# Moving one gate projection behind the inversion wait in a gated delta-rule layer kernel

## The edit

In `solve` of TensorE, the first piece of the gate projection of chunk 2 no longer stands ahead of the wait for the inverse; it is issued after `crossed(s, 1)`, ahead of the third v transpose. The second piece stays behind `crossed(s, 3)`. ScalarE reads both pieces in the order in which it did before; its loop is only written in another way.

```diff
             def solve(s):
 
-                gate_products(s, 2, 0)
                 pe.wait_ge(t32_step, s.val(T32_STEPS, T32_STEPS - 1))
                 for k in range(NCH + 3):
                     if k in (1, 3):
                         crossed(s, k)
-                    if k == 3:
-                        gate_products(s, 2, 1)
+                        gate_products(s, 2, k // 2)
                     if 1 <= k < NV - 2:
                         v_transposes(s, k + 1)
                     if k in (0, 2):
                         crossed(s, k)
...
                 silu(s, NBLK - 1)
-                gates(s, 2, 0)
                 for c in range(NCH):
-                    if c == 2:
-                        gates(s, 2, 1)
+                    if c in (0, 2):
+                        gates(s, 2, c // 2)
                     if c < NCH - 1:
                         v_tokens(s, c + 2)
```

## The program it belongs to

```python
x = L0_attn_hidden_states
xn = _layernorm(x, axis=-1)
x = x + attn(xn, ...) + ffn(xn, ...)

# attn: 6 heads, key width 64, value width 128
q = short_conv(hidden_states @ Wq, conv_wq)      # k and v alike; short_conv ends with silu
beta = sigmoid(hidden_states @ Wb)
g = -exp(A_log) * softplus(hidden_states @ Wa + dt_bias)
o = gated_delta_rule(q, k, v, g, beta)           # S = S*exp(g); S += k (v - k S) beta; o = q S
gate = (hidden_states @ Wg).reshape(b, t, NUM_HEADS, HEAD_V)
o = o * rsqrt(mean(o * o, -1, keepdims=True) + EPS) * norm_weight
o = o * silu(gate)
return o.reshape(b, t, VALUE_DIM) @ Wo

# ffn: three weight matrices rebuilt by a spline from control points
inter = silu(hidden_states @ gate_w.T) * (hidden_states @ up_w.T)
return inter @ down_w.T
```

## The kernel as it stood

| what | before |
|---|---|
| time, median of 3 executions | 833.77 us (829.15 to 843.95) |
| the profiled execution's own time | 843.95 us |
| its span | 842.1 us |
| TensorE matmul busy | 773.5 us (92%) |
| VectorE busy | 576.4 us (68%) |
| ScalarE busy | 475.8 us (56%) |
| GpSimd busy | 359.3 us (43%) |
| granted TensorE clock, mean | 0.959 |

### Its profile

The page is one execution under the profiler, slowest core; times in us unless marked ns, Lnnn a source line. Parts: engine busy times, 40 slices in busy tenths (PEclk is TensorE's granted clock), DMA queues, the critical chain, the costliest instruction groups (busy, mean ns, idle before and its releaser), DMA issues. The chain is left out here.

```text
span 842.1 us, 15481 instructions
## 1 busy us (share of the span) xinstructions
PE 773.5 (92%) x5688; PEld 457.1 (54%) x5688; DVE 576.4 (68%) x1411; ACT 475.8 (56%) x1090; POOL 359.3 (43%) x393
## 2 busy tenths in 40 slices
PE   2989698998989999989999998999699999999998
PEld 1455376656557656647675655765234444444443
DVE  5799957769986778984877995567865444454400
ACT  3768736656875765783765695568653333333200
POOL 5158886657883553793454685024330000000000
PEclk9999779999999999987999995999999999999999
DMA  7320131330012140003022001066852412222011
GB/s 209 134 88 17 50 65 44 101 82 23 14 49 80 30 151 26 1 12 111 11 102 76 26 0 36 6 214 156 198 182 70 138 50 74 77 63 63 38 51 37
DMA packets 51760, 62.20 MB, mean 74 GB/s; under 512 B 14023, under 2 KB 36924, under 8 KB 51686
## 3 DMA queue, kind: packets, MB, share of 16 engines
q1 hardware_dynamic: 45078, 44.45, 18.3%
q0 software_dynamic: 4224, 13.11, 5.1%
q10 hardware_dynamic: 2384, 3.67, 1.3%
HBM read 33.69 MB, written 19.73 MB: 63 GB/s over the span
## 5 line engine op out<-in xcount | busy, mean ns | idle before, releaser
L670 PE MATMUL bank<-x_parts,w 128*128 128x512 f16 x576 | 136.9, 384 | 1.8 <-DVE x_parts L1048 1.5
L2133 DVE TENSOR_TENSOR hh<-sg,pu 128x512 f32<-128x512 f32 x64 | 44.0, 687 | 90.1 <-ACT sg L2101 88.1
L670 PE MATMUL bank<-w,x_parts 128*128 128x384 f16 x384 | 84.4, 364 | 15.3 <-ACT V L1486 15.3
L670 PEld LDWEIGHTS bank<-x_parts,w 128*128 128x128 f16 x576 | 59.3, 106 | 63.8 <-issue 6.8
L2013 POOL DMA_DIRECT2D yr<-y_attn x16 | 8.8, 554 | 191.1 <-DMA out<-yr 191.0
L2101 ACT ACTIVATE sg<-pg 128x512 f32<-128x512 f32 x64 | 38.0, 593 | 65.3 <-PE pg L2048 65.3
L670 PEld LDWEIGHTS bank<-w,x_parts 128*128 128x128 f16 x384 | 40.3, 116 | 42.1 <-ACT V L1486 16.2
L1091 DVE SCALAR_TENSOR_TENSOR cv<-raw,taps,cv 128x512 f32<-128x512 f32 x72 | 57.3, 847 | 0.6
L1706 POOL TENSOR_TENSOR rn<-t,mhalf 128x6 f32<-128x6 f32 x16 | 22.8, 1423 | 75.6 <-DVE t L1277 75.6
L1189 DVE TENSOR_TENSOR bank<-bank,inv 128x60 f32<-128x60 f32 (+32 forms) x184 | 47.1, 285 | 2.2
L2061 PE MATMUL pd<-dw,it 128*128 128x512 f16 x128 | 48.5, 379 | 0.0
(11 more groups left out here) (308 smaller groups left out, 2063.6 us busy)
## 6 DMA issues: line engine op xcount, KB each, us to landing
xr<-in_x SPq DMA_DIRECT2D x16, 256.0 KB, 2.7
y_attn<-xr SPq DMA_DIRECT2D x16, 256.0 KB
down_rows<-inv SPq DMA_DIRECT2D x8, 512.0 KB
yr<-y_attn POOLq DMA_DIRECT2D x16, 256.0 KB, 2.9
out<-yr SPq DMA_DIRECT2D x16, 256.0 KB, 2.2
xb<-in_x SPq DMA_DIRECT2D x3, 1024.0 KB
xn_hi<-x_parts POOLq DMA_DIRECT2D x4, 512.0 KB
xn_lo<-x_parts POOLq DMA_DIRECT2D x4, 512.0 KB
```

Of the source, the lines that this page charges most:

```text
L670: ins = nc.tensor.matmul(out, a, b, start=first and i == 0, stop=last and i == 2)
L2133: v.tensor_tensor(hh[:, i % 2, :], sg[:, i % 2, :], pu[i % 2][:], ALU.mult).then_inc(h_ready, 1)
```

## On the chip

Run time went up by 0.53%.

| | before | changed |
|---|---|---|
| time, median of 13 executions each | 831.65 us (829.15 to 849.54) | 836.62 us (834.56 to 837.62) |
| ratio, 95% interval | | 1.0053 (1.0039 to 1.0066) |
| execution profiled | 843.95 us | 835.69 us |
| its span | 842.1 us | 833.8 us |
| granted TensorE clock, mean | 0.959 | 0.970 |

The change costs 0.53%, 4.4 us.

A forecast was written before the change was run, and what follows sets the result against it. TensorE was taken to bound the kernel where the change acts; added idle time of 4.02 + 1.08 + 0.10 + 0.10 = 5.3 us on its path went with a forecast of 838.5 us, range 830 to 846.

The forecast's parts named there:

- TensorE bounds the kernel there; time is lost where its path grows: In the solves, TensorE works almost without a gap (10.62 of 10.70 us, 17.45 of 18.00); only its idle time counts.
- Idle time grows by 4.02 us in the first stage, 1.08 in the second, 0.10 in the third and fourth, 5.3 in all: TensorE ahead of the inverse, four stages: idle until the inverse comes adds 5.3 us to the path, 0.6% of the time.
- In the first stage the 4.02 us of the piece fall behind the inverse and are lost: First stage: the piece had finished before the inverse, filling a wait for VectorE; moved behind it, it costs 4.02 us.
- The second stage costs 1.08 us: Second stage, ahead of the inverse: TensorE's idle time grows from 242.23 to 243.31 us, 1.08 us more.
- The third and fourth stage cost 0.10 us each: Fourth stage: idle time grows from 510.55 to 510.65 us, 0.10 us; the third was taken to be like it.
- The clock can move it either way: low through the second solve, or a piece that meets a higher clock: Low clock through the second solve: 3.9 us more; piece at higher clock: about 0.9 us back in each of three stages.

## Review

### Why the time was forecast well, and which steps missed

Main cause: TensorE's clock in the later solves. With the gate piece moved away, TensorE leaves its pause ahead of the third and fourth solve on 48 products of 32x32 instead of on 12 matmuls of 384 columns, and around that moment the granted clock fell to 1.2 GHz; the stretch from the inverse to the fifth v transpose, behind the second gate piece, then took 12.03 and 10.69 us, where a trace of the kernel before at 833.77 us has 9.27 and 9.17 at 2.4 GHz. That is 4.3 us, beside a measured loss of 4.4 us (ratio 1.0053, 1.0039 to 1.0066); TensorE's idle time in these two stages grew by only 0.17 us each. With 14 matmuls that nobody reads filling the pause of these two stages, the stretches took 9.16 and 9.14 us in the moved order, and the kernel 829.46 us (ratio to before 0.9940, 0.9902 to 0.9978). In the first stage the change did add idle time, 2.97 us, and the clock gave back 3.43; in the second it cost 1.30 us of idle time and 0.71 of clock. Not shown is what makes the clock fall: the pause was 3.47 us instead of 3.28, other work came behind it, and in some executions the kernel before was at 1.2 GHz in these solves as well (both in the one of 843.95 us).

Point by point:

- *TensorE bounds the kernel there; time is lost where its path grows.* Right for the last three solves: TensorE was busy for over 99% of the stretch in both kernels, and outside the solves the two traces agree within 0.6 us except where the clock dips. In the first solve of the kernel before it was busy for 11.31 of 12.47 us; the prediction judged the gaps from the second and third solve alone.
- *Idle time grows by 4.02 us in the first stage, 1.08 in the second, 0.10 in the third and fourth, 5.3 in all.* Nearly right for the pauses: the four waits ahead of the solves sum to 22.0 us, against 15.2 for the bank and 1.0 for the inverse in the trace of 833.77 us, 5.8 us more. Inside the first solve, though, a wait of 1.10 us for VectorE was filled by the moved piece, where hardly a gap had been expected; all in all the idle time grew by 4.6 us.
- *In the first stage the 4.02 us of the piece fall behind the inverse and are lost.* This step missed, and it was the largest term. The piece does fall behind the inverse, but the stretch was 0.53 us shorter, not 4.02 longer. One part is the filled wait of 1.10 us. The other is the clock: in the old order it was 0.62 in this stretch and the second piece took 4.02 us; with the first piece between the small products the clock was back at 2.4 GHz before the second, which took 2.12. With the move made in the first stage alone the kernel took 1.0001 of the time before (0.9961 to 1.0042), and the stretch 11.93 us against 12.47.
- *The second stage costs 1.08 us.* It cost 2.17: 1.43 us of the piece that had lain ahead of the inverse, 0.39 for a piece of 3.89 instead of 3.50 us, 0.54 for small products of 1.49 instead of 0.95, less 0.19 elsewhere.
- *The third and fourth stage cost 0.10 us each.* This missed the other way: 2.76 and 1.52 us. The rows read had shown the piece there at 4.02 us, low clock already; they came from an execution of 843.95 us. In the one of 833.77 us it took 2.12 us, so there was a high clock to lose. With the move made in the later stages alone, the ratio was 1.0039 (1.0010 to 1.0067), which does not exclude the 1.0015 that this step and the one before allowed; the three stretches do, with 11.24, 11.95 and 10.74 us against 9.29, 9.27 and 9.17.
- *The clock can move it either way: low through the second solve, or a piece that meets a higher clock.* The right worry with the wrong places, and not in the sum: it was lost in the last three solves and won in the first.

The total came out by luck, because two misses cancelled: 4.5 us too many in the first stage, 5.2 too few in the later ones (2.17 + 2.76 + 1.52 = 6.45 against 1.28). A clock dip elsewhere in the trace of before gave back another 3.5 us.

### What to carry to other kernels

In this kernel an independent block of dense matmuls was worth two things: the wait that it fills, and the clock of what follows; where small products come right after a wait, look at the granted clock of the stretch in both orders before moving the block. Before pricing a term with a row, see whether the traced execution is one of the usual time, since a row taken at 1.2 GHz hides a loss of clock. If nothing useful fits into such a pause, matmuls whose result nobody reads can fill it: 14 of them in each of two pauses went with 829.46 us against 836.62 (measured in separate series; by ratios to the kernel before, 0.9940 against 1.0053).

### What the runs showed of the hardware

- In the third solve, two pauses of nearly one length ended differently: 3.28 us and then 12 matmuls of 384 columns left the granted clock at 1.00 throughout; 3.47 us and then 48 products of 32x32 showed 0.86 in the last 1.8 us of the pause and 0.50 for the next 5.4 us. The work behind the pause does not decide it alone: in an execution of 834.50 us with the fourth stage left as before, the clock fell 1.3 us into the 12 matmuls behind a pause of 3.31 us and stayed at 0.50 for 13.4 us. Filled with 3.19 us of matmuls, the pause of the third solve shrank to 0.49 us and kept 1.00, and the same 48 products took 0.95 us instead of 1.49. The Trainium skill, "TensorE: Matmul & The Clock Gate", section "What's actually happening", says that the default state is throttled and that activity releases the throttle; the fall around the pause and the return to 1.00 at about 381.7 us, under unbroken work, agree.
- The same 12 matmuls of 384 columns took 4.02 us at 1.2 GHz and 2.12 us at 2.4 GHz. The Trainium skill, in the section "Wait — 56ns, not 53.3ns?" of the same page, gives start to start as the columns over 1.2 GHz, or over 2.4 GHz plus about 2.5 ns; for 384 columns that is an estimate of 320 and 162.5 ns by that page. The difference over 11 steps would be 1.73 us; measured is 1.90.
- Filling a pause isn't enough in itself. In the kernel before, 20 and 14 extra matmuls ahead of the piece left the stretches of the first two solves at 0.60 and 0.72, the third and fourth at 1.00, and the ratio at 0.9997. The clock fell there at about 104.6 us, inside a wait of 1.15 us, and at about 247.9 us, among small products behind a wait of 1.03 us: no long pause stood ahead of either fall.
- The order and the filler also went with the spread: the changed kernel's 13 executions lie within 3.1 us, the 12 with the piece moved in the later stages alone within 3.2, the 10 of the kernel before with its pauses filled within 3.1, and the 12 of the changed kernel filled in the third and fourth stage within 1.8. With the piece moved in the first stage alone, 12 executions spread over 17.7 us. And two traces of the kernel before differ by 10 us in span (842.1 and 831.9), with a clock of 0.50 in the third and fourth solve of the one and 1.00 in the other: a duration read in one of them need not hold for the other.
